# Path masks of a routed feed-forward layer: built by DMA broadcast in place of matmuls and copies, with four banks for the inner products

### What does this kernel compute?

```python
# attention: x = x + LN(attn(LN(x)))
# feed-forward on x' = LN(x), features D = 256, paths P = 9, DM = 64:
x_mixed = mix_kernel[0] * xp[:, :-2] + mix_kernel[1] * xp[:, 1:-1] + mix_kernel[2] * xp[:, 2:]
h = einsum('bsd,pdm->bspm', x_mixed, W1) + b1
stacked_paths = einsum('bspm,pmd->bspd', h, W2) + b2
scores = tanh(x_mixed @ Wo1 + bo1) @ Wo2 + bo2
weights = one_hot(argmax(scores, -1), P)
collapsed = einsum('bspd,bsp->bsd', stacked_paths, weights)
y = layernorm(x' + collapsed, gamma, beta)
# out = x + LN(y)
```

### What was edited?

The matrix `spread`, its matmuls and the copies of the masks are gone. The scalar engine copies the nine choice rows of a chunk from PSUM, stores them to DRAM, waits for that store, and loads them back with four DMAs per chunk: two that give each of the first eight paths to 64 partitions, one for the ninth path, one for the nine bias rows. The masks of a whole batch lie in SBUF (`masks`). The four banks serve the inner products in turn, and the choice turn comes ahead of the first inner product in the later batches.

```diff
+    choice_d = nc.dram_tensor("choices", (B, NP, T), BF16).ap()
...
-        choice = part([P, T], BF16)
-        maskb = part([P, 2, CHUNK], BF16)
+        choice = part([NP, T], BF16)
+        masks = part([P, PP, T], BF16)
...
             def choices(b):
                 for c in range(CHUNKS):
+                    tokens = slice(c * CHUNK, (c + 1) * CHUNK)
+                    if b:
+                        act.wait_ge(hm_ready, CHUNKS * PP * (b - 1) + PP * (c + 1))
                     act.wait_ge(choice_done, CHUNKS * b + c + 1)
-                    act.copy(choice[0:NP, c * CHUNK:(c + 1) * CHUNK], bank(6 + c)[0:NP, :]).then_inc(choice_copied, 1)
-
-            def mask(b, k, first):
-                c, pp = divmod(k, PP)
-                if pp == FULL:
-                    return
-                m = FULL * c + pp
-                if m >= 2 or not first:
-                    act.wait_ge(hm_ready, hm_count(b, m - 2))
-                act.wait_ge(mask_done, CHUNKS * PP * b + k + 1)
-                act.copy(maskb[:, m % 2, :], bank(2 + k % 2)).then_inc(mask_copied, 1)
+                    act.copy(choice[:, tokens], bank(6 + c)[0:NP, :]).then_inc(choice_copied, 1)
+                    act.wait_ge(choice_copied, CHUNKS * b + c + 1)
+                    act.dma_start(choice_d[b, :, tokens], choice[:, tokens]).then_inc(choice_kept[c], 16)
+                for c in range(CHUNKS):
+                    tokens = slice(c * CHUNK, (c + 1) * CHUNK)
+                    act.wait_ge(choice_kept[c], 16 * (b + 1))
+                    for a in range(2):
+                        act.dma_start(masks[a * DM:(a + 1) * DM, 0:FULL, tokens],
+                                      choice_d[b, 0:NP - 1, tokens].rearrange("(k a) t -> a k t", a=2)[a]
+                                      .unsqueeze(0).broadcast_to([DM, FULL, CHUNK])).then_inc(masks_ready[c], 16)
+                    act.dma_start(masks[DM:P, FULL, tokens],
+                                  choice_d[b, NP - 1:NP, tokens].broadcast_to([DM, CHUNK])).then_inc(masks_ready[c], 16)
+                    act.dma_start(masks[0:NP, FULL, tokens], choice_d[b, :, tokens]).then_inc(masks_ready[c], 16)
...
             def inner(b, k):      # vector engine
+                if pp == 0:
+                    dve.wait_ge(masks_ready[c], 16 * 4 * (b + 1))
                 if pp == FULL:
-                    dve.wait_ge(mask_done, CHUNKS * PP * b + k + 1)
-                    dve.tensor_tensor(hm[:, pp, c * CHUNK:(c + 1) * CHUNK], path[:, c * CHUNK:(c + 1) * CHUNK],
-                                      bank(2 + k % 2), ALU.mult).then_inc(hm_ready, 1)
+                    dve.tensor_tensor(hm[:, pp, tokens], path[:, tokens], masks[:, pp, tokens],
+                                      ALU.mult).then_inc(hm_ready, 1)
...
-                dve.wait_ge(mask_copied, i + 1)
-                dve.scalar_tensor_tensor(hm[:, pp, c * CHUNK:(c + 1) * CHUNK], bank(m % 2),
-                                         b1c[:, pp:pp + 1], maskb[:, m % 2, :], ALU.add,
+                dve.scalar_tensor_tensor(hm[:, pp, tokens], bank(m % 4),
+                                         b1c[:, pp:pp + 1], masks[:, pp, tokens], ALU.add,
                                          ALU.mult).then_inc(hm_ready, 1)
...
             def inner(b, k, first):      # tensor engine
-                if m >= 2 or not first:
-                    pe.wait_ge(hm_ready, hm_count(b, m - 2))
+                if m >= 4 or not first:
+                    pe.wait_ge(hm_ready, hm_count(b, m - 4))
                 for u in range(U):
-                    ins = pe.matmul(bank(m % 2), w1[:, u, pp * P:(pp + 1) * P],
+                    ins = pe.matmul(bank(m % 4), w1[:, u, pp * P:(pp + 1) * P],
...
             def sequence(b, first, last, ahead):      # tensor engine
+                choice_turn(b)
                 if not first:
                     inner(b, 0, first)
-                choice_turn(b)
                 inner(b, 1, first)
                 if first:
                     pe.wait_ge(y_read, 4 * B)
-                mask(b, 0, first)
-                mask(b, 1, first)
                 for k in range(2, CHUNKS * PP):
                     if not last and k in (7, 8):
                         turn(b + 1, k - 7)
                     inner(b, k, first)
-                    mask(b, k, first)
```

More of the change, by code:

```diff
@@ L78, in build @@
         bd = sb("bd", [P, 3 * U, P])
-        spread = sb("spread", [P, PP * P], BF16)
         wu = sb("wu", [P, U, E])
@@ L245, in build @@
         choice_copied = sem("choice_copied")
-        mask_done = sem("mask_done")
-        mask_copied = sem("mask_copied")
+        choice_kept = [sem(f"choice_kept{c}") for c in range(CHUNKS)]
+        masks_ready = [sem(f"masks_ready{c}") for c in range(CHUNKS)]
         inner_done = sem("inner_done")
@@ L258, in build @@
         block = ctx.enter_context(nc.Block())
-        BLOCKS_MADE, ALL_MADE = 5, 23
+        BLOCKS_MADE, ALL_MADE = 5, 17
         W_ATTN = 1 + 3 * U
@@ L388, in more_constants @@
                 const(pool.memset(w2[0:DM, PP - 1, :], 0.0))
[L389 to L396, removed]
                 assert made[0] == ALL_MADE
@@ L458, in _ @@
             const(pool.memset(hid[DM:DM + 1, :], 1.0))
-            const(pool.memset(choice[:, :], 0.0))
+            const(pool.memset(masks[:, PP - 1, :], 0.0))
             const(pool.memset(path[0:DM, :], 1.0))
```

### What did one profiled run look like?

How to read it: one execution, slowest core, us unless ns; L and a number is a source line. 1 busy time by engine, 2 the same in 40 slices (tenths; PEclk the granted TensorE clock), 3 DMA queues, 4 the chain that set the end, 5 groups by cost and what they waited for, 6 DMA issues and landing times.

```text
span 869.9 us, 18759 instructions
## 1 busy us (share of the span) xinstructions
PE 761.5 (88%) x7294; PEld 347.0 (40%) x7294; DVE 337.9 (39%) x829; ACT 600.5 (69%) x743; POOL 103.5 (12%) x122
## 2 busy tenths in 40 slices
PE   4948879999999999999999999998968987989780
PEld 2524443333333333333333333332844735647270
DVE  7946970110110011011101110110874979795864
ACT  2423449999999999999999999998044343261211
POOL 5412220000000000000000000000110113121223
PEclk9969899999999999999999999999989999999995
DMA  4599342632652464156326623600000001000011
GB/s 155 165 194 191 118 146 74 76 45 32 75 67 33 48 73 60 25 62 73 44 30 73 73 36 37 73 0 0 1 1 0 1 1 49 1 24 25 0 49 48
DMA packets 43917, 49.61 MB, mean 57 GB/s; under 512 B 9334, under 2 KB 31295, under 8 KB 43879
## 3 DMA queue, kind: packets, MB, share of 16 engines
q1 hardware_dynamic: 37218, 46.89, 31.5%
q10 hardware_dynamic: 6660, 2.23, 1.2%
HBM read 31.93 MB, written 17.17 MB: 56 GB/s over the span
## 4 chain that ended last, share of the span: by engine, by line
PE 66%; DVE 13%; ACT 9%; issue 6%; ACTq 2%; DMA 1%; POOL 1%; SPq 1%; POOLq 0%; DVEq 0%
PE psum L1194 24%; PE psum L1210 23%; ACT region L584 8%; PE psum L1327 5%; PE psum L1300 3%; PE psum L1131 2%; PE psum L1119 2%; DVE region L935 2%; PE psum L1250 2%; DMA qk_parts<-comb 1%; PE psum L1273 1%; DVE region L999 1%; PE psum L1135 1%; POOL ln_v_rstd L403 1%; DVE ln_t_stats L696 1%
## 5 line engine op out<-in xcount | busy, mean ns | idle before, releaser
L584 ACT ACTIVATE region<-psum 128x1024 f32<-128x1024 f32 x512 | 471.2, 1215 | 10.2 <-PE psum L1194 10.2
L1194 PE MATMUL psum<-region 99*32 99x512 bf16 x4096 | 291.1, 381 | 13.5 <-ACT region L584 7.9
L1210 PE MATMUL psum<-region 128*32 128x512 f32 x2048 | 266.2, 592 | 1.1 <-issue 0.8
L1194 PEld LDWEIGHTS psum<-region 99*32 99x32 bf16 x4096 | 98.1, 95 | 264.4 <-issue 119.8
L850 DVE STREAM_TRANSPOSE region<-psum 128x512 f32<-128x512 f32 x32 | 22.9, 717 | 429.1 <-PE psum L1210 429.0
L1210 PEld LDWEIGHTS psum<-region 128*32 128x32 f32 x2048 | 62.5, 110 | 56.3 <-issue 5.0
L1300 PE MATMUL psum<-region,w 128*128 128x512 f32 x128 | 66.9, 648 | 14.6 <-DVE vall L970 14.6
L1327 PE MATMUL psum<-w,vall 128*128 128x256 f32 x320 | 71.0, 380 | 0.0
L1327 PEld LDWEIGHTS psum<-w,vall 128*128 128x128 f32 x320 | 60.6, 190 | 9.8 <-issue 1.4
L446 POOL COPY region<-vall 128x512 f32 (+1 forms) x16 | 9.8, 615 | 415.1 <-PE psum L1210 415.1
L643 ACT CAST region<-psum 128x512 bf16<-128x512 f32 x32 | 18.3, 585 | 43.1 <-PE psum L1316 43.1
(11 more groups left out here) (132 smaller groups left out, 613.7 us busy)
## 6 DMA issues: line engine op xcount, KB each, us to landing
region<-qk_parts SPq DMA_DIRECT2D x192, 128.0 KB
qk_parts<-comb SPq DMA_DIRECT2D x48, 256.0 KB, 3.1
xall<-in_L_attn_x SPq DMA_DIRECT2D x8, 512.0 KB, 3.5
out<-region SPq DMA_DIRECT2D x8, 512.0 KB, 2.9
w<-in_L_ffn_W ACTq DMA_DIRECT2D x2, 256.0 KB
w<-in_L_ffn_W ACTq DMA_DIRECT2D x1, 512.0 KB
shift_parts<-zeros SPq DMA_DIRECT2D x1, 384.0 KB, 2.3
region<-shift_parts SPq DMA_DIRECT2D x14, 24.0 KB
```

The lines of the kernel that those rows point to most:

```text
L584: act.activation(probs[:, s % PROBS, :], bank(2 * SLOT[s], 2), ACT.Exp, scale=SCALE).then_inc(exp_done, 1)
L1194: ins = pe.matmul(bank(2 * SLOT[s] + c)[strip:strip + 32, :], krows[g][0:ROWS, j, kt * P + strip:kt * P + strip + 32], qrows[g][0:ROWS, j, ...
L1210: ins = pe.matmul(bank(6 + c)[j * 32:(j + 1) * 32, :], vst[g][:, kt, j, :], probs[:, (m * JH + j) % PROBS, c * CHUNK:(c + 1) * CHUNK], sta ...
```

### What were the times without the change?

| | |
|---|---|
| time, median of 3 runs | 873.98 us (873.79 to 874.71) |
| profiled execution: time, span | 871.59 us, 869.9 us |
| granted tensor clock, mean | 0.964 |
| PE busy | 761.5 us, 88% |
| DVE busy | 337.9 us, 39% |
| ACT busy | 600.5 us, 69% |
| POOL busy | 103.5 us, 12% |
| feed-forward batches, start of the choice turn | 658.7, 701.5, 754.1, 803.0 us |

### Did it help?

The edit hardly moved the run time (+0.48%).

| | before | after |
|---|---|---|
| time, median of 5 runs | 873.98 us (873.27 to 874.71) | 877.98 us (877.15 to 879.49) |
| ratio after / before, 95% interval | | 1.0048 (1.0028 to 1.0068) |
| profiled execution: time, span | 871.59, 869.9 us | 879.39, 877.7 us |
| granted tensor clock, mean | 0.964 | 0.951 |
| PE / DVE / ACT busy | 761.5 / 337.9 / 600.5 us | 759.0 / 337.0 / 584.6 us |

The change makes the kernel 4.0 us slower. The two profiled executions lie 7.8 apart, 3.8 more than the medians; 1.8 of the 7.8 arose before the first choice, where the edit changes only a few constants, so the traces are read for where time went and the medians for how much.

A forecast was written before the change was run, and what follows sets the result against it. The change acts in the last 215 us, four batches, paced by the vector engine's ten-slot loop from the second on. Later batches +5.5, first -2, last -6.2 sum to -2.7, so 871.3 us, range 864 to 881.

The forecast's parts named there:

- the three later batches: From choice copies to first masked product: 2.0 to 2.4 later per batch, less 0.5 from fewer loop waits; about +5.5 us.
- the first batch: Paced by tensor engine and copies; four banks and no copies let the mix begin 2 us earlier.
- The way that the loss comes: Head of each batch: an added chain of two DMAs, with copy, small store, issue and mask load before the first product.
- the earlier choice turn: Later batches: the choice goes ahead of the first inner product, which took 1.88, and saves about 1.9 us.
- the loop: Vector engine's loop over ten slots in the later batches: fewer waits return 0.5 us.
- The issue of four loads: Head of each batch: issue listed in the chain between store and mask load, with no size of its own.
- the store: Head of each batch: small store of the choice rows, estimated at 2.3 us from the nearest store.
- The last batch: Four banks let the tensor engine run the first two outer products during the vector engine's loop; about -6.2 us.
- The danger that was named: Broadcast loads and their scalar-engine issue take 3 us more; later batches start 3 later, first gains nothing; about 882 us.
- The tensor clock: Smaller risk toward slower: a lower tensor clock after new pauses of that engine; no size given.

### Why was the prediction wrong?

The forecast was 871.3 us, 2.7 faster; the kernel takes 878.0, 4.0 slower, inside the stated range of 864 to 881 but on the other side.

**Main cause.** The masks now come over a store to DRAM and a load back, and the vector engine sits idle for them at the head of every batch: from the choice turn (the turning of the one-hot rows) to the first masked product it takes 8.1 to 8.9 us where it took 3.5, 19.4 more over four batches. The other effects of the change give back some 16, and a lower clock took up to 3. With the wait alone taken away, all DMAs kept and a fixed mask read instead, the kernel took 860.85, ratio 0.9836 to the kernel before against 1.0048. With the wait kept but 4 us of the engine's other work moved into it, the ratio was 0.9929.

**The steps that failed.** The forecast added +5.5 for the three later batches, -2 for the first and -6.2 for the last. In the traces these were +9.4, -0.1 and -6.3, with +3.0 of a lower clock that had no term in the sum. The largest miss is the price of the later batches, 3.9 too low; the gain of the first batch, which did not come, is a miss of 1.9 and the one where the mechanism was wrong.

**The way that the loss comes: right.** The prediction put the loss in a chain of copy, store, issue and load at the head of each batch. Putting the choice turn back behind the first inner product raised the ratio from 1.0048 to 1.0100: that chain does set the pace.

**The three later batches, predicted +5.5, in the traces +9.4 without the clock: mis-sized.** From the first choice copy to the first product about 7 was estimated in place of 3.1, the earlier choice turn was to return 1.9 and the loop 0.5. Those values give 4.5 for three batches; the prediction's 2.0 to 2.4 a batch, of which the upper end has no working, gives up to 5.7. Measured are 7.6 to 8.4 for the chain. The issue of four loads, 0.5 to 0.6 each in series on the scalar engine, was named but not priced, and the first three put 1.85 on the chain; the store was cheaper than its estimate of 2.3 in two of these batches (1.31) and not in the other (2.21). The earlier turn returned 1.5 to 1.7, not 1.9, and the loop returned 0.04 to 0.16 per batch, not 0.5. Whether loads issued from another engine, or fewer of them, would shorten the chain was not tested.

**The first batch, predicted -2, measured -0.1: wrong in its mechanism.** The prediction let four banks shorten this batch and left out that the same wait stands before it too. The banks did shorten the loop from first product to mix, by 5.0 (18.46 to 13.44), but the first product came 4.9 later after the choice turn. With DMA masks and two banks the loop was 18.2, so the shorter loop is the banks' doing. With the fixed mask and no wait, choice turn to mix took 20.2, against 21.9 before and after the change: without the wait 1.7 of the forecast 2 is there. In that kernel the scalar engine's issuing of loads held up work that the mix waits for.

**The last batch, predicted -6.2, measured -6.3: right.** The first two outer products run during the vector engine's loop. With two banks they started 21.0 instead of 12.3 after the first product, and from the first product to the end of the kernel it took 6.8 longer.

**The danger that was named.** The strongest way to the other side was said to be loads and issue that take 3 us more in each batch, with no gain in the first, for a time of about 882. It came in part: the chain of the later batches took 0.9 more than estimated on average, and the first batch gained next to nothing.

**The tensor clock, named as a smaller risk and left out of the sum: +3.0 in the profiled execution.** The tensor engine, finished early, paused 7.9 ahead of the hidden matmuls of the second batch; they ran at a granted clock of 0.54, near the lower of the two levels (1.2 GHz), and took 6.67, before 3.70 at 1.00 (2.4 GHz) after a pause of 3.3. With the pause filled by 8 matmuls of no use they took 3.70. The Trainium skill, "TensorE: Matmul & The Clock Gate", Part 1, says that the throttled state is the default and that activity releases it; these rows agree. How much of the 4.0 between the medians the clock carries is open: with the pause filled the ratio was 1.0016 (0.9990 to 1.0043), an interval that overlaps the changed kernel's (1.0028 to 1.0068).

The stages sum to 9.4 - 0.1 - 6.3 + 3.0 = +6.0 in the traces against +4.0 in the medians; the other 2.0 is the difference between single executions and was not traced further.

### What carries over to other kernels?

Engine work that hides behind another engine is worth little to remove: without the mask matmuls and copies the loops of the later batches, which the vector engine fills with other work, were only 0.04 to 0.16 us shorter. A chain of DMAs that replaces such work is paid whole if its consumer comes first in its engine's order. Before taking such a chain, look for work that the consumer can do ahead of it: here 4 us of it moved in front of the wait turned 0.5% slower into 0.7% faster. And charge a new wait to every stage that has it, including those where the change also gives a gain.

### What did the runs show of the hardware?

- Issuing one DMA kept the scalar engine's queue 0.27 (9 KB store), 0.63 (256 KB load to 64 partitions), 0.64 (64 KB load to 64 partitions) or 0.51 us (9 KB load), so its time did not follow the bytes. Eight loads per batch took about 5 us.
- The 9 KB store had landed 1.31 to 1.33 after its issue in three batches and 2.21 in the second. The Trainium skill, "DMA: Bandwidth & Descriptors", Anatomy of one DMA, gives about 2.0 us of fixed time for a DMA issued by GpSimd, due mostly to completion; this store, from the scalar engine, was quicker in three batches of four.
- The tensor engine's pause ahead of the eight hidden matmuls of the second and third batch, and the time of the eight, in the traces of all the kernels here (us): 0.7 to 1.1: 3.70; 2.7: 3.70; 3.3: 3.70; 3.8: 5.40; 5.0: 5.62; 5.4: 5.26 and 6.61; 6.5: 6.36; 7.9: 6.67; 9.1: 5.32 and 5.97. The same pause of 5.4 came with two times 1.35 apart, so its length alone does not set the loss.
- An f32 matmul of 128x128 weights with 512 columns took 0.87 at the full clock (15 of them ran 13.04).
- Reading the mask of the ninth path from SBUF as bf16 instead of from PSUM left the product's time at 0.68.
